# A two-layer sign convolution on eight cores: all four groups' band matrices resident, and their making and loading some pairs earlier

**Profile.** One profiled execution on the slowest core, in us unless ns is written; L12 is line 12 of the kernel. 1 busy time (PEld: TensorE's weight loads), 2 busy tenths in 40 slices (PEclk: granted clock), 3 DMA queues, 4 the chain that ended last, 5 costly groups with the idle time before them and its releaser, 6 DMA issues.

```text
span 198.9 us, 5410 instructions; the slowest of 8 cores (191.8 to 198.9 us)
## 1 busy us (share of the span) xinstructions
PE 174.8 (88%) x1649; PEld 156.2 (79%) x1649; DVE 166.6 (84%) x324; ACT 150.6 (76%) x287; POOL 97.6 (49%) x138
## 2 busy tenths in 40 slices
PE   6819889799992999999995999999969999999960
PEld 2315679799992899999985999989958999999940
DVE  6616698799991799999994799999987999999891
ACT  3430598999993599999994789999995999995400
POOL 3700065666660566666662366656655666666100
PEclk9975999999999799999998799999999999999997
DMA  4838999999999999999999999999999998755536
GB/s 98 217 95 214 223 232 222 255 335 313 356 247 253 327 333 313 368 291 349 300 264 319 355 338 316 301 314 333 324 288 378 381 369 320 234 202 165 165 108 217
DMA packets 9998, 54.88 MB, mean 276 GB/s; under 512 B 1651, under 2 KB 2102, under 8 KB 9970
## 3 DMA queue, kind: packets, MB, share of 16 engines
q1 hardware_dynamic: 9748, 54.22, 89.3%
q10 hardware_dynamic: 222, 0.31, 0.4%
HBM read 28.19 MB, written 26.31 MB: 274 GB/s over the span
## 4 chain that ended last, share of the span: by engine, by line
DMA 41%; PE 24%; SPq 12%; DVE 8%; issue 6%; ACT 5%; DVEq 1%; ACTq 1%; POOL 0%; POOLq 0%
DMA band_rows<-rows 30%; PE slots L626 21%; DMA bands<-sum_rows 10%; SPq L263 5%; DVE pairs L548 4%; DVE signs L539 4%; SPq L260 3%; SPq L238 3%; ACT unread L375 2%; SPq L248 2%; ACT unread L387 2%; PE slots L571 1%; PE slots L600 1%; DMA row_taps<-k 1%; ACT compared L412 1%
## 5 line engine op out<-in xcount | busy, mean ns | idle before, releaser
L626 PE MATMUL slots<-signs,bands 113*128 113x224 bf16 x1536 | 160.6, 263 | 9.6 <-DMA bands<-sum_rows 8.1
L626 PEld LDWEIGHTS slots<-signs,bands 113*128 113x128 fp8e4 x1536 | 146.4, 100 | 19.8 <-issue 11.8
L539 DVE SCALAR_TENSOR_TENSOR signs<-slots,pairs 112x448 bf16<-112x448 f32 x128 | 79.3, 683 | 0.8 <-PE slots L600 0.7
L548 DVE TENSOR_TENSOR pairs<-pairs,slots 112x448 f32<-112x448 f32 x128 | 73.1, 616 | 2.5 <-PE slots L626 2.5
L387 ACT ACTIVATE unread<-slots 112x896 bf16<-112x896 f32 x62 | 56.2, 913 | 15.1 <-PE slots L626 14.7
L375 ACT ACTIVATE unread<-pairs 112x896 bf16<-112x896 f32 x61 | 57.3, 946 | 5.8 <-issue 5.8
L353 POOL TENSOR_SCALAR steep<-pairs,means 112x896 bf16<-112x896 f32 x30 | 30.4, 1012 | 45.1 <-DVE means L531 45.1
L412 ACT ACTIVATE compared<-pairs,means 112x896 bf16<-112x896 f32 x30 | 31.1, 1036 | 11.2 <-DVE means L531 11.2
L326 POOL TENSOR_SCALAR signs<-steep 112x896 bf16<-112x896 bf16 x30 | 28.4, 948 | 4.9 <-POOL steep L353 4.2
L326 POOL TENSOR_SCALAR signs<-compared 112x896 bf16<-112x896 bf16 x30 | 28.5, 952 | 0.0
L343 POOL TENSOR_TENSOR pair_sums<-pair_sums,conv_sums 112x2 f32<-112x2 f32 x31 | 6.0, 195 | 32.7 <-ACT unread L387 32.7
(11 more groups left out here) (35 smaller groups left out, 22.2 us busy)
## 6 DMA issues: line engine op xcount, KB each, us to landing
pairs<-x SPq DMA_DIRECT2D x32, 784.0 KB, 24.5
out<-pairs SPq DMA_DIRECT2D x30, 784.0 KB, 25.0
bands<-band_rows SPq DMA_DIRECT2D x12, 148.7 KB
out<-pairs SPq DMA_DIRECT2D x2, 392.0 KB, 3.3
out<-pairs SPq DMA_DIRECT2D x4, 196.0 KB, 3.1
band_rows<-rows SPq DMA_DIRECT2D x3, 152.2 KB
bands<-band_rows SPq DMA_DIRECT2D x4, 74.2 KB
band_rows<-rows ACTq DMA_DIRECT2D x1, 152.2 KB
```

Of the source, the lines that this page charges most:

```text
L539: nc.vector.scalar_tensor_tensor(sign_of(1, i, channels), slot_of(i)[:, channels, :], minus_mean1(i), item(i)[:, channels, :], ALU.subtrac ...
L548: nc.vector.tensor_tensor(where, where, taken, ALU.subtract).then_inc(added, 1)
L626: last = nc.tensor.matmul(slots[:, p % SLOTS, c, 0:PAIR * W], bands[:, g % BAND_RING, at:at + M], signs[layer][:, p % RING, c, :, dx:dx + ...
```

**Starting point.**

| | before |
|---|---|
| median of 3 runs, us | 201.37 (198.56 to 204.71) |
| profiled execution, span of the slowest core, us | 198.9 |
| spans of the eight cores, us | 191.8 to 198.9 |
| PE busy, us (share) | 174.8 (88%) |
| DVE busy | 166.6 (84%) |
| ACT busy | 150.6 (76%) |
| POOL busy | 97.6 (49%) |
| the DMA queue of SyncE, share of 16 engines | 89.3% |
| pair in, 784 KB, median issue to landing, us | 24.5 |
| pair out, 784 KB, median issue to landing, us | 25.0 |
| bytes moved, mean rate | 54.88 MB, 276 GB/s |

**Reference program.**

```python
def _L0_conv_ref(x, kernel):
    xq = ste_sign(x)          # +1 where x >= 0, else -1
    kq = ste_sign(kernel)
    ...
    out = jax.lax.conv_general_dilated(xq, rhs, window_strides=(1, 1), padding='SAME', feature_group_count=C, ...)
    return out

def _gn(v, G=32, eps=1e-5):
    B_, H_, W_, C_ = v.shape
    g = v.reshape(B_, H_, W_, G, C_ // G)
    m = jnp.mean(g, axis=(1, 2, 4), keepdims=True)
    s = jnp.var(g, axis=(1, 2, 4), keepdims=True)
    return ((g - m) / jnp.sqrt(s + eps)).reshape(v.shape)

x = x + _L0_conv_ref(_gn(x), L0_conv_kernel)
x = x + _L1_conv_ref(_gn(x), L1_conv_kernel)
```

**Modification.** The tile `bands` gets four places, one for each group, and with them the wait for the group two before falls away. Placing the taps moves from five to seven pairs ahead of the group's first pair, storing the rows from four to six. The bands of groups 2 and 3 are loaded two pairs ahead in SyncE's order, those of group 1 after pair 0 and not after pair 2. The rows of group 1 are stored ahead of the loads of pairs 6 and 7.

```diff
-BAND_RING = 2
+BAND_RING = 4
...
-PLACE_AHEAD, STORE_ROWS_AHEAD = 5, 4
-FIRST_LOAD_BANDS_PAIR = 2
+PLACE_AHEAD, STORE_ROWS_AHEAD, LOAD_BANDS_AHEAD = 7, 6, 2
+FIRST_LOAD_BANDS_PAIR, STORE_ROWS_BEHIND = 0, 6
...
         def load_bands_pair(g):
-            return GROUP_PAIRS * (g - 1) if g >= BAND_RING else FIRST_LOAD_BANDS_PAIR
+            return GROUP_PAIRS * (g - 1) - LOAD_BANDS_AHEAD if g > 1 else FIRST_LOAD_BANDS_PAIR
...
-            for p in range(3, FETCHED):
+            for p in range(3, STORE_ROWS_BEHIND):
                 load(p)
             store_rows(sp, 1)
+            for p in range(STORE_ROWS_BEHIND, FETCHED):
+                load(p)
...
                 for g in range(1, GROUPS):
-                    if g >= BAND_RING and p == store_rows_pair(g):
+                    if g > 1 and p == store_rows_pair(g):
                         store_rows(sp, g)
                     if p == load_bands_pair(g):
                         sp.wait_ge(rows_stored, DMA * (g + 1))
-                        if g >= BAND_RING:
-
-                            sp.wait_ge(conv1_ready, len(PARTS) * GROUP_PAIRS * (g - 1))
                         load_bands(sp, g, 0, REGION - 1, bands_loaded[g])
                         load_sums(sp, g)
...
-                for g in range(BAND_RING, GROUPS):
+                for g in range(2, GROUPS):
                     if p == place_pair(g):
                         dve.wait_ge(rows_stored, DMA * g)
                         place_taps(g)
```

**After the run.** The edit saved 4.5% of the run time.

| | before | after |
|---|---|---|
| median, us | 200.78 (198.56 to 204.71, 4 runs) | 190.64 (190.21 to 192.83, 4 runs) |
| ratio, 95% interval | 1 | 0.955 (0.946 to 0.963) |
| profiled execution: slowest core, us | 198.9 | 188.8 |
| profiled execution: all cores, us | 191.8 to 198.9 | 185.2 to 188.8 |
| mean of eight cores: span, us | 195.96 | 187.41 |

The three means are worked out from the eight cores of each profiled execution.

What follows compares the result with a forecast made beforehand. TensorE was taken to set the pace between group changes. Stops of 8.1 us plus 2.5 for the clock, less 1 for VectorE, made 9.6, taken as 9 off 201.4: 192.5 us expected, range 188 to 199.

Steps and rivals of the forecast that it cites:

- TensorE sets the pace and its stops for bands, 8.1 us on the slowest core, go: At the first use of groups 1 to 3's bands: TensorE's three stops, 8.1 us together, 3.5 at the longest, would vanish.
- The clock gives back 2.5 us: In the thin stretches from 60 and 100 us: matmuls would run at the full-clock pace, saving 2.5 us.
- VectorE may wait for the rows of group 1, 1 us: Near 35.20 us: VectorE, placing group 2's rows after pair 1, might wait for group 1's rows; 1 us charged.
- the row store would land some six us sooner: Group 1's row store, with pairs 6 and 7 behind it, would land some 6 us sooner, near 36.
- The loads move by some 9 us, against waits of at most 3.5: Groups 2 and 3: rows and bands move two pairs ahead, some 9 us at 4.6 per pair, exceeding the 3.5 us wait.
- The strongest rival: DMA share 1.01 to 1.02: transfers limit, TensorE waits for pairs instead, ending near 200 us; within 2% was given 0.20.

**Why the prediction was right.**

The prediction was 192.5 us, 9 us off the time before; 190.64 was measured, against 200.78. The main cause is the one it named: TensorE no longer stops at the first use of a new group's band matrices. A kernel in which TensorE alone ran through those points, on the first group's bands, with every transfer in its old place, took 190.77 us against 199.10 for the kernel before on the same chip (ratio 0.959, where the change has 0.955).

- *TensorE sets the pace and its stops for bands, 8.1 us on the slowest core, go.* They fell from 6.57 to 0.35 us in the mean of the eight cores, and none was left on the slowest.
- *The clock gives back 2.5 us.* On the slowest core before, the stops of 3.50 and 2.49 us made the next 48 matmuls 1.26 and 1.56 us longer, 2.8 together, and the stop of 2.12 us made them no longer. PE's busy time fell by 3.3 us in the mean (174.79 to 171.49) for the same matmuls; some 0.4 us of that is not from these stops, as 30 matmuls near 25 us, well ahead of the first of them, took 4.7 us in place of 3.1 on four cores before and on two after. Stops and busy time together are 9.5 us; the mean span fell by 8.55, so about 1 us of idle time came back elsewhere. The granted clock in the stretches from 60 and 100 us rose from 0.83 and 0.91 to 1.00. The Trainium skill, "TensorE: Matmul & The Clock Gate", Part 1, has the clock at either 2.4 or 1.2 GHz by how busy the engine has been; the trace agrees, since behind a stop of 3.5 us the next 48 matmuls took 6.14 us and those after them 4.88.
- *VectorE may wait for the rows of group 1, 1 us.* It waited for nothing, so the term was put too high. That the row store would land some six us sooner without two loads of 784 KB ahead of it was nearly right: the mean of the eight cores is at most 9.5 us after its issue, and with the store alone put back behind those two loads it is 14.7. The wait that was charged is real, too. With that store put back VectorE waited on every core, up to 5.4 us, and the kernel took 196.24 us. What stood behind the term was worth more than the prediction saw: the move of the store is worth 1.6% of the time by the medians, about a third of the gain (ratio 0.971, 0.957 to 0.984, without it, and 0.955, 0.946 to 0.963, with it; the intervals overlap, but no run of the one lies among the runs of the other). The size is less sure than the direction: in the mean span of the eight cores it is 1.5 to 2 us (189.50 with it put back, against 187.45 for the change and 188.05 with the band load of group 1 put back), and in the one traced execution only two cores had TensorE stand longer.
- *The loads move by some 9 us, against waits of at most 3.5.* For group 3 this step was wrong in size. Its row store was issued 15.5 us sooner (99.03 and 83.51 us, on the slowest cores of the two traces), but rows and bands then lay 29.9 us apart, not 27.1, and SyncE stood for 9.4 us. So the bands were issued 12.7 us sooner (126.13 and 113.44), but TensorE, which no longer stopped before, also reached them 8.4 us sooner (147.6 and 139.2). The lead grew by some 4 us and not by 9, and the bands came just in time: two cores still waited 1.2 and 1.6 us for them.
- *The strongest rival: the transfers are the limit, since their share is over 1.* It has fallen with the run in which only the stops went, at a DMA share of 1.01 to 1.02 and 338 to 348 GB/s. The Trainium skill, "Perfetto Trace Analysis", Identifying the Most-Contended Engine, calls the occupancy of the sixteen DMA engines misleading for this purpose; the trace agrees, with that share beside a TensorE that waited for no transfer.
- What the prediction did not see is that the parts can't be added up. It took each stop as a term of its own. Moved alone, group 1's part brought nothing (ratio 1.007, 0.999 to 1.016): the stop at 60 us, which half of the cores had (1.2 us in the mean of eight), was gone, but TensorE still stopped at the two later changes for 4.8 us in the mean, where it had been 5.4. Groups 2 and 3 alone brought 2.8% (0.950 to 0.994), as VectorE, placing their taps earlier, met group 1's rows still in flight for 4.0 us in the mean. Together the two brought 4.5%. The intervals of the ratios would still allow a plain sum. The mean span of the eight cores hardly does: 0.1 us off for group 1 alone, 5.5 for groups 2 and 3 alone, and 7.2 for both, though groups 2 and 3 alone have two executions only.

Not settled: why the stop that went with group 1's part alone did not show in the time, as the later stops did not grow in the one execution traced; and whether fewer than four places would do. Loading a group two pairs ahead of the old place, while the group two before it is still in use, was not tried with two or three.

**What to carry to other kernels.**

Where a small transfer shares a queue with large ones, its time to land grows with what lies ahead of it, so its place in the issuing order counts: here, moving it ahead of two loads of 784 KB took its landing from 14.7 to 9.5 us in the mean of the cores. Before something is moved ahead, follow the whole loop that it is part of (here: place, store, land, load, land, and the tile free for the next placing), as the link that moved less becomes the stop: put one link back and see. And to tell "this wait is the cost" from "the transfers are the limit", let the waiting engine read what is already there, with all transfers unchanged in order; here one run told.

**What the hardware showed that was not expected.**

- A transfer share of 1.00 to 1.02 all through the middle of the kernel went with no wait of TensorE for a pair: the queue was full of work issued well ahead, and 4.5% less time was had with the same 54.88 MB (276 GB/s before, 291 after). The share says nothing of room to spare either: from 60 to 70 us it was 1.02 both at 293 GB/s before and at 346 after.
- The same small row store, 152 KB, took 9.8 us to land for group 1 and 29.9 for group 3 in one execution (core 3 after: 22.63 to 32.46 and 83.51 to 113.44 us, where SyncE waited for it each time; for group 2, 42.51 to 61.94 us, it had landed before SyncE came to it).
- The eight cores lose unequally: in the run with the row store put back, seven cores ended between 186.9 and 189.8 us and one at 194.7, and that one, with the longest wait for rows, set the time.
